# Attention rows and masks in the order of the nodes, with every eighth column of a tile as matmul weights

## The diff under test

The rows a, b and d, both masks and the columns of the attention tiles stand in the order of the nodes (partition, then block). VectorE first copies column d into a tile of its own; the rows in DRAM are laid out so that each partition writes eight words in a row. The masks are written to every eighth element. The products read every eighth column of a tile as weights. The adjacency tiles loaded from DRAM keep their order.

```diff
+def in_node_order(columns):
+
+    return columns.rearrange("p (q k) -> p k q", k=K)
+
+
+def by_blocks(columns):
+
+    return columns.rearrange("p (k q) -> p k q", k=K)
...
+        d_col = sb("d_col", [P, PAIR, K])
...
-        d_row = nc.dram_tensor("d_row", [PAIR, K, P], F32, kind="Internal").ap()
-        ab_row = nc.dram_tensor("ab_row", [PAIR, 2, K, P], F32, kind="Internal").ap()
+        d_row = nc.dram_tensor("d_row", [PAIR, P, K], F32, kind="Internal").ap()
+        ab_row = nc.dram_tensor("ab_row", [PAIR, 2, P, K], F32, kind="Internal").ap()
...
-                sp.wait_ge(h_ev.sem, h_ev.level(u, (b + 1) * K // 2 - 1))
-                with nc.allow_non_contiguous_dma(reason="one word of each node, into the order of the tiles' columns"):
-                    sp.dma_start(d_row[b].rearrange("k p -> p k"), haug[:, b, :, F + 2]).then_inc(d_out.sem, 16)
+                sp.wait_ge(d_ready.sem, d_ready.level(u, b))
+                sp.dma_start(d_row[b], d_col[:, b]).then_inc(d_out.sem, 16)
...
-                             d_row[b].rearrange("(o k) p -> o (k p)", o=1).broadcast_to([P, N])).then_inc(d_in[b].sem, 16)
+                             d_row[b].rearrange("(o p) k -> o (p k)", o=1).broadcast_to([P, N])).then_inc(d_in[b].sem, 16)
...
-                    sp.dma_start(ab_row[b].rearrange("a k p -> p a k"), ab_col[:, b]).then_inc(ab_out.sem, 16)
+                sp.dma_start(ab_row[b].rearrange("a p k -> p a k"), ab_col[:, b]).then_inc(ab_out.sem, 16)
...
-                                          ring[:, s % RING, i * P:(i + 1) * P], haug[:, b, k, 0:PVW],
+                                          in_node_order(ring[:, s % RING, :])[:, i, :], haug[:, b, k, 0:PVW],
...
-                link(v.tensor_scalar(neg[:, k, :], ring[:, k, :], 0.0, MASKED, ALU.is_le, ALU.mult))
+                to = in_node_order(neg[:, k, :])
+                link(v.tensor_scalar(to, by_blocks(ring[:, k, :]), 0.0, MASKED, ALU.is_le, ALU.mult))
...
-                v.tensor_scalar(neg[:, k, k * P:(k + 1) * P], diag, 0.0, MASKED, ALU.is_le, ALU.mult).then_inc(neg_done, 1)
+                v.tensor_scalar(to[:, k, :], diag, 0.0, MASKED, ALU.is_le, ALU.mult).then_inc(neg_done, 1)
...
+                to = in_node_order(to[:, nth(k), :])
...
-                link(v.tensor_scalar(to[:, nth(k), :], ring[:, k, :], 0.0, *ops))
+                link(v.tensor_scalar(to, by_blocks(ring[:, k, :]), 0.0, *ops))
...
+                v.tensor_copy(d_col[:, b, :], haug[:, b, :, F + 2])
```

More of the change, by code:

```diff
@@ L245, in ab_to_all @@
                 for a, signal in ((1, b_row_in), (0, a_row_in)):
-                    sp.dma_start(rows_ab[:, b, a], ab_row[b, a].rearrange("(o k) p -> o (k p)", o=1).broadcast_to([P, N])
+                    sp.dma_start(rows_ab[:, b, a], ab_row[b, a].rearrange("(o p) k -> o (p k)", o=1).broadcast_to([P, N])
                                  ).then_inc(signal[b].sem, 16)
@@ L702, in neg_of @@
                 dve.wait_ge(a_lo_done, k + 1)
-                link(v.tensor_scalar(neg[:, k, :], ring[:, k, :], 0.0, MASKED, ALU.is_le, ALU.mult))
+                to = in_node_order(neg[:, k, :])
+                link(v.tensor_scalar(to, by_blocks(ring[:, k, :]), 0.0, MASKED, ALU.is_le, ALU.mult))
                 diag = ring[:, k, k * P:(k + 1) * P]
                 link(v.tensor_tensor(diag, diag, ident[:], ALU.add))
-                v.tensor_scalar(neg[:, k, k * P:(k + 1) * P], diag, 0.0, MASKED, ALU.is_le, ALU.mult).then_inc(neg_done, 1)
+                v.tensor_scalar(to[:, k, :], diag, 0.0, MASKED, ALU.is_le, ALU.mult).then_inc(neg_done, 1)
             def mask_of(k):
                 to, ops = (neg_t, (MASKED, ALU.is_le, ALU.mult)) if on_pool(k) else (mask_t, (None, ALU.is_gt))
+                to = in_node_order(to[:, nth(k), :])
                 dve.wait_ge(at_in[k], 16)
-                link(v.tensor_scalar(to[:, nth(k), :], ring[:, k, :], 0.0, *ops))
+                link(v.tensor_scalar(to, by_blocks(ring[:, k, :]), 0.0, *ops))
                 diag = ring[:, k, k * P:(k + 1) * P]
                 link(v.tensor_tensor(diag, diag, ident[:], ALU.add))
-                v.tensor_scalar(to[:, nth(k), k * P:(k + 1) * P], diag, 0.0, *ops).then_inc(mask_done, 1)
+                v.tensor_scalar(to[:, k, :], diag, 0.0, *ops).then_inc(mask_done, 1)
             def sub_y_lo(t, c):
```

## The program it belongs to

```python
# layer 0, with both matrices equal to adj: hops [x, Ax, 2AAx - x, Ax, 2AAx - x], then
x = layernorm(x + relu(concat(hops) @ Theta1 + bias))
# layer 1
h = x @ W
e_src, e_dst = h @ a_src, h @ a_dst
e = leaky_relu(e_src[:, :, None] + e_dst[:, None, :], 0.2)
e = where(adj + eye == 0, -1e9, e)
x = layernorm(x + elu(softmax(e, axis=-1) @ h))
```

## Baseline

| what | value |
|---|---|
| median of three runs | 583.14 us (579.82 to 584.55) |
| profiled execution, own time / span | 576.57 us / 574.8 us |
| granted TensorE clock, mean | 0.871 |
| busy, share of span | PE 71%, VectorE 63%, ScalarE 47%, GpSimd 35% |
| chain that ended last, by kind | DMA 43%, VectorE 25%, PE 14%, ScalarE 9%, issue 6% |
| in it, columns a and b to DRAM | 15% |
| in it, column d to DRAM | 13% |

### Profiler output for the unedited kernel

The page is one execution under the profiler, slowest core; times in us unless marked ns, Lnnn a source line. Parts: engine busy times, 40 slices in busy tenths (PEclk is TensorE's granted clock), DMA queues, the critical chain, the costliest instruction groups (busy, mean ns, idle before and its releaser), DMA issues.

```text
span 574.8 us, 8226 instructions
## 1 busy us (share of the span) xinstructions
PE 410.0 (71%) x3170; PEld 398.5 (69%) x3170; DVE 361.6 (63%) x749; ACT 269.5 (47%) x522; POOL 199.4 (35%) x237
## 2 busy tenths in 40 slices
PE   3989997946995799955896699838987750028480
PEld 3989987946895699955896599838986750028470
DVE  3586633423964697445954777446945949498973
ACT  4411251032436954344427944335529942346954
POOL 0003400020963242033954251018935440443363
PEclk9999998978997899977996989959997895559695
DMA  8454101024043003026032002034042042412001
GB/s 309 167 187 135 38 11 73 2 73 156 11 10 101 20 1 111 1 74 192 10 31 89 11 1 111 5 89 174 11 70 61 1 110 37 110 37 74 1 19 55
DMA packets 40267, 39.95 MB, mean 70 GB/s; under 512 B 26914, under 2 KB 32420, under 8 KB 39716
## 3 DMA queue, kind: packets, MB, share of 16 engines
q1 hardware_dynamic: 33620, 30.19, 17.9%
q10 hardware_dynamic: 5328, 5.05, 4.9%
q0 software_dynamic: 1280, 4.20, 2.0%
HBM read 30.94 MB, written 4.29 MB: 61 GB/s over the span
## 4 chain that ended last, share of the span: by engine, by line
DMA 43%; DVE 25%; PE 14%; ACT 9%; issue 6%; POOL 2%; SPq 1%; ACTq 0%; POOLq 0%; DVEq 0%
DMA ab_row<-ab_col 15%; DMA d_row<-haug 13%; DVE rows_ab L752 10%; PE hop_ps L605 7%; DVE ring L772 5%; DMA rows_ab<-ab_row 5%; DMA ring<-d_row 4%; DMA xres<-xn 3%; ACT ring L395 3%; DMA xn<-in_x 3%; DVE ring L779 3%; ACT xn L372 2%; PE misc_ps L559 1%; PE pv_ps L605 1%; PE pv_ps L621 1%
## 5 line engine op out<-in xcount | busy, mean ns | idle before, releaser
L621 PE MATMUL pv_ps<-haug,ring 128*128 128x129 f32 x1024 | 129.5, 285 | 68.0 <-DVE ring L779 59.3
L621 PEld LDWEIGHTS pv_ps<-haug,ring 128*128 128x128 f32 x1024 | 124.2, 200 | 71.4 <-DVE ring L779 62.2
L772 DVE SCALAR_TENSOR_TENSOR ring<-rows_ab,haug,ring 128x1024 f32<-128x1024 f32 x64 | 87.0, 1366 | 83.5 <-DMA rows_ab<-ab_row 70.9
L322 POOL TENSOR_TENSOR ring<-ring,neg_t 128x1024 f32<-128x1024 f32 x24 | 66.0, 2749 | 185.4 <-DVE ring L772 185.2
L605 PE MATMUL hop_ps<-z_hi,a_hi 128*128 128x256 f32 x256 | 82.7, 323 | 54.8 <-DVE xn L732 29.5
L752 DVE CUSTOM_DVE_ANT_0 rows_ab<-neg,ring 128x1024 f32<-128x1024 bf16 x64 | 85.2, 1332 | 46.6 <-DMA ring<-d_row 45.3
L395 ACT ACTIVATE ring<-rows_ab,d 128x1024 f32<-128x1024 f32 x64 | 73.4, 1160 | 71.6 <-DMA rows_ab<-ab_row 67.7
L403 ACT ACTIVATE ring<-ring 128x1024 f32<-128x1024 f32 x64 | 68.4, 1070 | 68.9 <-POOL ring L322 36.0
L605 PEld LDWEIGHTS hop_ps<-z_hi,a_hi 128*128 128x128 f32 x256 | 56.4, 221 | 57.1 <-DVE xn L732 30.7
L605 PE MATMUL hop_ps<-z_lo,a_hi 128*128 128x256 f32 x256 | 79.5, 310 | 0.0
L605 PE MATMUL hop_ps<-z_hi,a_lo 128*128 128x256 f32 x256 | 78.8, 308 | 0.0
(11 more groups left out here) (83 smaller groups left out, 623.0 us busy)
## 6 DMA issues: line engine op xcount, KB each, us to landing
rows_ab<-ab_row SPq DMA_DIRECT2D x16, 512.0 KB, 4.9
xt_sb<-in_xt ACTq DMA_DIRECT2D x36, 128.0 KB, 2.3
ring<-in_adj SPq DMA_DIRECT2D x8, 512.0 KB, 9.0
xn<-in_x SPq DMA_DIRECT2D x4, 1024.0 KB, 5.3
ring<-in_adjt SPq DMA_DIRECT2D x8, 512.0 KB, 4.8
ring<-d_row SPq DMA_DIRECT2D x8, 512.0 KB, 5.1
xres<-xn SPq DMA_DIRECT2D x8, 512.0 KB, 5.9
out<-rows_ab POOLq DMA_DIRECT2D x16, 256.0 KB, 2.9
```

The costliest lines, as they stand in the source:

```text
L322: nc.gpsimd.tensor_tensor(ring[:, s % RING, :], ring[:, s % RING, :], neg_t[:, nth(s % K), :], ALU.add).then_inc(zm_done.sem, 1)
L621: mm = nc.tensor.matmul(pv_ps[:, bank, at * PVW:(at + 1) * PVW], ring[:, s % RING, i * P:(i + 1) * P], haug[:, b, k, 0:PVW], start=(k == 0 ...
L772: v.scalar_tensor_tensor(tile, rows_ab[:, b, 0], haug[:, b, k, F + 2:F + 3], tile, ALU.add, ALU.max).then_inc(z_done.sem, 1)
```

## Forecast, written ahead of the run

It took the kernel to be bound by a DRAM round trip: columns written one word per node, returning as rows, while exponentials and the next x wait. Sum: 583 - 60 - 18 + 5 = 510 us, range 484 to 548.

## Measured

New time over old: 1.0135, so slower.

The kernel became slower: 590.00 us, median of four runs (588.62 to 591.58), against 583.01 us before; ratio 1.0135, 95% interval 1.0089 to 1.0182 (the two medians alone give 1.0120). The change is small but clear of noise. The profiled execution after took 588.62 us with a span of 586.8 us; that of before, with a span of 574.8 us, was faster than any timed run of its kernel, so sums over passes against it differ by 7 to 9 us from the differences of the medians.

The account below looks back on a forecast made before the run.

Parts of the forecast that it names:

- The writes are long because every word is its own piece, and shorten to about 3 us: Four DRAM column writes per pass, 43.1 us together, fall to 3 us each; about 30 us off a pass's chain.
- Three passes gain 20 us each, the last one 18: Shorter writes save 60 us over three passes, limited by TensorE's idle time, and 18 us in the last, limited by VectorE.
- TensorE then bounds the steady passes: In a steady pass TensorE is busy 102.6 of 129.0 us, so only some 26 us of idle time can go.
- Strided weights cost each product 0.01 us, so 10 us, of which 5 us went into the sum: Doubtful term: 1024 weight loads of 200 ns reading every eighth column; 10 us if 0.01 us more each, 5 us counted.
- worst case: Strided loads take 400 ns, none hidden: 205 us more on TensorE against some 78 us saved, about 710 us.
- Masks written to every eighth element cost nothing: Mask writes on VectorE, first pass only, where it has room; no time was put into the sum for them.
- its term for the weights: The 5 us added to the sum for products reading every eighth column as weights.
- The rival that denser work on TensorE or more readers of the tiles slow the loads: Follow-up rival: density or company in the ring, not stride, slows products' loads; with plain weights above 300 ns, near 590 us.

## Afterwards

### Why the prediction was wrong

The main cause of the outcome is the products' weight loads. Read at every eighth column, a load takes 336 ns instead of 192 (medians), and the products of one tile of exponentials (16 records in the trace) 3.82 us instead of 1.79. TensorE, which the shorter writes had just freed from its waits, became the limit in the middle passes, busy 125.46 of 126.37 us in one of them, and in the two stretches of products near the end of the last pass, 30.9 and 30.8 us. With plain weights put back alone the changed kernel took 505.06 us instead of 590.00, so the strided loads cost 84.9 us; added alone to the kernel before they cost 41.7 us. The masks written to every eighth element cost another 17.2 us (505.06 against 487.89 us with plain masks as well). Against that stand 96.8 us that the rows' new way through DRAM saves by itself (487.89 against 584.66 us).

Point by point:

- The writes are long because every word is its own piece, and shorten to about 3 us: right and too cautious. They took 8 to 13 us and land in 1.4 to 1.6 us in the median, with 4 or 8 KB as before and an eighth of the pieces. The row that the 3 us came from, the output's write, was not one of many short runs: it moves 256 KB, in packets of 3.3 KB in the mean (4.20 MB in 1280).
- Three passes gain 20 us each, the last one 18: the mechanism was right, the sizes low in the first two and too high in the last. With only the DMA part of the change the passes, counted from one first d write to the next, took 92.3, 105.2, 100.2 and 105.4 us where they had taken 124.5, 129.2, 121.4 and 118.3, gains of 32.2, 24.0, 21.2 and 12.9 us.
- TensorE then bounds the steady passes: nearly so for a pass with all three stages, where it was busy 96.97 of 105.24 us with only the DMA part. The prediction drew the wrong conclusion from it: on an engine that is about to become the limit, most of what its instructions grow by is paid (84.9 us here, where the products' busy time grew from 131.6 to 250.6 us), and the one term on that engine had no row to stand on.
- Strided weights cost each product 0.01 us, so 10 us, of which 5 us went into the sum: this is the step that failed. The tile of 16 records grew by 2.03 us, 0.127 us a record and not 0.01, and 84.9 us reached the end instead of 5. The prediction named the doubt, gave 400 ns a load as its worst case with nothing hidden (710 us), and then priced the likely case with a number that no row supports. The measured load, 335 ns in the mean, lies much nearer to that worst case; what kept the time at 590 us was that the shorter writes paid for it.
- Masks written to every eighth element cost nothing, since they are made in the first pass only, where VectorE has room: wrong in the second half. A mask operation grew from about 0.67 us to 2.46 us (bf16) or 1.34 us (bytes), and the room was smaller than that: the first d write came at 97.25 us instead of 81.41, and with plain masks put back beside plain weights the time fell by 17.2 us. The whole of it is on the path, for the later passes start from that write.

Without its term for the weights the prediction's sum is 505 us, and with plain weights the kernel took 505.06 us. That agreement is luck: the rows saved 96.8 us and not 78, and the masks, put at nothing, took 17.2 us of it back.

The rival that denser work on TensorE or more readers of the tiles slow the loads is out: in the kernel before, with its waits, the strided load took the same 335 ns in the mean. The granted clock is out too, since it was 1.00 (2.4 GHz) in the middle passes of the changed kernel and lower, 0.88 to 0.90, in the kernel before.

With the load at a stride of one, two, four and eight words the medians are 192, 196, 330 and 336 ns. The Trainium skill, page "Advanced Engine Details and Errata", section "SBUF Cachelines", says that lines have 16 bytes and that at least two hits on a line are needed to hide the access latency; these four medians agree, since two words of four bytes from a line are free and one is not. The page does not speak of weight loads, and no run here shows that the lines are the mechanism; the runs show the step.

### What to carry to other kernels

A new layout moves its cost to whoever reads or writes across it: the eight-word runs that made a small DMA write six to nine times shorter made 1024 weight loads 1.7 times longer, on the engine that the shorter write turned into the limit. Before such a trade, ask which engine bounds the kernel once the wait is gone, and price every access of it whose pattern changes by a measurement, not by the size of the doubt. For words of four bytes, measure a stride of two: its loads were nearly free here (196 against 192 ns), but a whole kernel laid out in runs of two words, with its shorter runs in DRAM, was not tried.

### What the runs showed of the hardware

- A 128 x 128 weight load of 4-byte words took 192, 196, 330 and 336 ns (medians) at strides of 1, 2, 4 and 8 words; the products of a tile took 1.79, 1.88, 3.73 and 3.81 us in a row (the first with plain weights throughout).
- A mask operation of VectorE over 128 x 1024 elements took 0.66 to 0.68 us with neighbouring elements written, 2.46 to 2.48 us with bf16 written every 16 bytes, 1.34 us with bytes written every 8 bytes.
- 4 KB from 128 partitions to DRAM took 8.3 to 13.0 us on the chain as 1024 single words, and 1.4 us (median) as 128 runs of 32 bytes.
